# A transformer tower on one core: where in a step the attention sums of four heads are turned and gathered

### What does this kernel compute?

```python
def _longformer_attn(x, att_mask, Wq, bq, Wk, bk, Wv, bv, Wo, bo, w, gidx):
    ...
    sb_flat = sb.reshape(b, H, s, 3 * w)          # scores of a block with three blocks of keys
    ...
    sg = jnp.einsum('bhsd,bhgd->bhsg', q, kg)
    probs = jax.nn.softmax(jnp.concatenate([sg, sb_flat], axis=-1), axis=-1)
    ...
    out = jnp.einsum('bhnqk,bhnkd->bhnqd', pb, vb).reshape(b, H, s, dh)
    out = out + jnp.einsum('bhsg,bhgd->bhsd', pg, vg)
    sfull = jnp.einsum('bhgd,bhsd->bhgs', qg, k) + ...
    og = jnp.einsum('bhgs,bhsd->bhgd', jax.nn.softmax(sfull, axis=-1), v)
    out = out.at[:, :, g].set(og)
    return out.transpose(0, 2, 1, 3).reshape(b, s, d) @ Wo.T + bo
...
for l in range(L):
    a = _longformer_attn(x, att_mask, Wq[l], ..., W, G_IDX)
    x = _ln(x + a, g1[l], beta1[l])
    h = jax.nn.relu(x @ W1[l].T + b1[l]) @ W2[l].T + b2[l]
    x = _ln(x + h, g2[l], beta2[l])
```

### What was edited?

In every step that holds `rows`, TensorE issues the four transposes ahead of the step's dense pieces, where they came behind them; VectorE runs `gather` ahead of the step's dense pieces likewise. The other engines' programs, the instructions themselves and their data are the same.

```diff
             for g in STEPS:
-                for m, p in items(g):
-                    pieces(m, p)
                 quad = quad_at(g, OUT_ROWS)
                 if quad is not None:
                     pe.wait_ge(o_free, quad + 1)
@@ TensorE
                     for t in range(NT):
                         mm = pe.transpose(bank[:, t * P:t * P + P], oT[:, quad % 2, t * P:t * P + P], ident[:, :])
                     dense.filled(mm, ("rows", quad))
+                for m, p in items(g):
+                    pieces(m, p)
                 if g == LAG_T:
```

### What did one profiled run look like?

How to read it: one execution, slowest core, us unless ns; L and a number is a source line. 1 busy time by engine, 2 the same in 40 slices (tenths; PEclk the granted TensorE clock), 3 DMA queues, 4 the chain that set the end, 5 groups by cost and what they waited for, 6 DMA issues and landing times. The chain is left out here.

```text
span 2216.6 us, 39247 instructions
## 1 busy us (share of the span) xinstructions
PE 1930.3 (87%) x11961; PEld 1292.4 (58%) x11961; DVE 1335.1 (60%) x4492; ACT 882.6 (40%) x1964; POOL 790.8 (36%) x1118
## 2 busy tenths in 40 slices
PE   6689999999999999999988768888787279999976
PEld 4235555555555555555554546566555169999973
DVE  2345655666556665566653646867765547777757
ACT  2144444444444444443433224656453123333334
POOL 0012322333223331233321221225667735555556
PEclk7588999999999999999987866988766689999995
DMA  6433442234422444224400224532221477777653
GB/s 161 77 53 47 74 73 55 38 56 73 74 52 48 73 73 74 51 39 59 73 21 14 64 68 88 109 68 60 52 62 38 131 248 230 230 233 226 197 162 124
DMA packets 118724, 207.72 MB, mean 94 GB/s; under 512 B 25396, under 2 KB 51510, under 8 KB 117992
## 3 DMA queue, kind: packets, MB, share of 16 engines
q1 hardware_dynamic: 105000, 183.86, 37.7%
q0 software_dynamic: 10176, 17.09, 2.3%
q10 hardware_dynamic: 3344, 4.26, 0.7%
HBM read 147.63 MB, written 64.66 MB: 96 GB/s over the span
## 5 line engine op out<-in xcount | busy, mean ns | idle before, releaser
L973 DVE CUSTOM_DVE_ANT_0 tower_masked<-seam_sbank,tower_band 128x258 f32<-128x258 f32 (+1 forms) x768 | 346.3, 488 | 154.6 <-PE seam_sbank L593 144.9
L2322 POOL DMA_INDIRECT scratch_yt<-experts_y,experts_rows x190 | 185.8, 978 | 180.8 <-DVE experts_y L2464 150.0
L865 ACT ACTIVATE seam_probT<-seam_tbank 128x384 f32<-128x384 f32 (+1 forms) x384 | 146.9, 434 | 247.5 <-PE seam_tbank L544 246.0
L757 POOL TENSOR_TENSOR tower_glob<-tower_vglob,tower_pglob 128x136 f32<-128x136 f32 x96 | 39.8, 415 | 482.2 <-DVE x L996 277.1
L865 ACT ACTIVATE tower_probT<-seam_tbank 128x384 f32<-128x384 f32 (+1 forms) x384 | 146.4, 433 | 161.2 <-PE seam_tbank L544 159.1
L514 PE MATMUL seam_dbank<-tower_oxT,tower_w 96*128 96x512 f32 x384 | 193.7, 628 | 8.3 <-ACT tower_oxT L902 7.0
L593 PE MATMUL seam_sbank<-seam_k_st,seam_q_st 49*128 49x258 f32 (+1 forms) x768 | 165.5, 425 | 32.6 <-DVE tower_negmax L973 19.0
L2380 PE MATMUL experts_ybank<-experts_w,experts_hid 128*128 128x128 f32 x1520 | 185.1, 275 | 0.0
L2368 PE MATMUL experts_hbank<-experts_zT,experts_w 128*128 128x256 f32 x760 | 181.7, 382 | 1.6 <-ACT experts_zT L2404 1.6
L2380 PEld LDWEIGHTS experts_ybank<-experts_w,experts_hid 128*128 128x128 f32 x1520 | 177.2, 192 | 0.1
L2417 ACT ACTIVATE experts_hid<-experts_hbank,experts_w 128x256 f32<-128x256 f32 x190 | 79.9, 471 | 205.6 <-PE experts_hbank L2368 205.6
(11 more groups left out here) (338 smaller groups left out, 3758.1 us busy)
## 6 DMA issues: line engine op xcount, KB each, us to landing
experts_w<-ew SPq DMA_DIRECT2D x95, 578.0 KB, 4.6
scratch_qk<-seam_qk SPq DMA_DIRECT2D x64, 384.0 KB, 3.6
seam_q_st<-scratch_qk SPq DMA_DIRECT2D x96, 192.0 KB, 8.8
seam_k_st<-scratch_qk SPq DMA_DIRECT2D x96, 192.0 KB, 12.0
experts_rows<-scratch_zs SPq DMA_DIRECT2D x95, 132.0 KB
scratch_kq<-seam_qk SPq DMA_DIRECT2D x8, 1024.0 KB, 4.5
experts_res<-scratch_yt SPq DMA_DIRECT2D x8, 1024.0 KB, 6.8
seam_q_st<-scratch_kq SPq DMA_DIRECT2D x48, 128.0 KB, 4.3
```

The source lines that it names most:

```text
L865: turned.copied(act.activation(probT[slot(u, e)][:, 0:n], bank[:, 0:n], ACT.Exp), ("t", u, e))
L973: scores.copied(dve.tensor_tensor_reduce(masked[:, group % 2, e, at:at + width(i)], bank[:, 0:width(i)], band[:, BAND_AT[i]:BAND_AT[i] + w ...
L2322: pool.indirect_dma_start(out=a["yt"], out_offset=bass.IndirectOffsetOnAxis(ap=rows[q % ZB][:, h, E:E + 1].bitcast(U32), axis=0), in_=y[q ...
```

### What were the times without the change?

| | |
|---|---|
| time, median of 3 runs | 2227.81 us (2219.63 to 2230.09) |
| profiled execution, its time and its span | 2218.41 us, 2216.6 us |
| TensorE matmul busy | 1930.3 us, 87% |
| VectorE busy | 1335.1 us, 60% |
| ScalarE busy | 882.6 us, 40% |
| TensorE matmul busy from 60 to 1190 us | 1060.65 of 1130 us, granted clock 0.95 |

### Did it help?

The kernel needs nearly the same time, 0.46% less.

| | before | with the change |
|---|---|---|
| median | 2227.53 us (2212.32 to 2232.68, 14 runs) | 2214.81 us (2203.15 to 2224.15, 14 runs) |
| ratio | 1 | 0.9954, 95% interval 0.9936 to 0.9972 |
| profiled execution, its time and span | 2218.41 us, 2216.6 us | 2218.15 us, 2216.3 us |
| TensorE / VectorE / ScalarE busy | 1930.3 / 1335.1 / 882.6 us | 1933.5 / 1344.3 / 881.5 us |

The account below looks back on a forecast made before the run. TensorE was taken as the tower's limit, its queue almost gapless. Terms -0.3 - 0.3 - 0.4 + 0.15 = -0.85 us per item, about -13 us over 15 to 16 items, less 2 held back: -11 us, 2217 us, range 2206 to 2228.

Parts of the forecast that it names:

- the three places: Three of an item's 24 steps, where transposes meet a dense piece: global token's scores, query projection, turn of the normalised rows.
- the two losses: Scores' exponential and probabilities slip 0.43 us, so next masks wait; normalised rows turned 0.43 us later, up projection waits 0.15 us more.
- The step with the global token's scores: Turn of x stops waiting 0.93 us for the gather, but late probabilities delay the next masks; 0.3 us per item kept.
- The waits for maxima: VectorE is free earlier, so part of 19.0 us goes: 0.3 us after the scores step, 0.4 after the query projection, per item.
- The second term: Waits for maxima after the query projection: 0.4 us less per item, because VectorE is free earlier beside it.
- The up projection: Where normalised rows are turned, they come 0.43 us later, so its wait (7.0 us in 15) grows by 0.15 us per item.
- waits that move: Allowance over the whole program: 2 us taken off about -13 us, giving -11 us.
- way to be slower: Late exponential and turned rows each cost 0.43 us, no maxima wait goes: +13 us, 2241 us; chance of slower 0.05.

### Why was the prediction right, and what in it was off?

The main cause of the outcome: with the transposes and the gather ahead of the dense pieces, VectorE's gather and the maxima behind it leave VectorE's queue early enough that TensorE no longer waits for them in three places of each item (0.93, 0.30 and 0.25 us in the trace before, none of them after), and two other waits, smaller in sum, come in exchange (0.63 us, and 0.15 us more of one that was there). An item of the tower (one of its 16 passes, a sequence in a layer) takes 68.52 us at full clock instead of 69.48 (ten items, 685.2 against 694.8 us). The whole program is 0.46% faster (ratio 0.9954, 0.9936 to 0.9972).

**The forecast of about 11 us less, 2217 us, inside 2206 to 2228.** Measured: 2214.81 us against 2227.53. It was right in direction and size, and in the three places and the two losses; that the size fits so well is in part luck, as said under the sum. Its chance of over 0.5% (0.47) stood against one of within 0.5% (0.48); the ratio came out just within.

**The step with the global token's scores.** The forecast was that the turn of x no longer waits 0.93 us for the gather, but that the scores' exponential and the probabilities behind it, late by 0.43 us in ScalarE's queue, make the next masks wait, so that 0.3 us is kept. Measured: the first wait goes (14.5 us in all to 2.1), a wait of the masks of 0.63 us comes, and the two steps up to the next masks take 0.11 + 0.19 = 0.30 us less. The slip itself measured 0.40 us: with TensorE's order alone changed, the turn's wait grew from 0.93 to 1.33 us. That the second wait is ScalarE's order is shown: with the exponential put behind the next probabilities the masks wait for nothing and most items take 67.93 us instead of 68.3. The Trainium skill, page "PSUM — Partial Sum Buffer", section "Engine vs sequencer instructions", says that the queues of ScalarE, VectorE and GpSimdE are strictly first in, first out; the traces agree: with the exponential ahead, the probabilities start only as it ends (658.30 us, behind an exponential that began at 657.63 and took 0.69), 1.00 us after the first of the turned scores that they read; with it behind, they start 0.37 us after these (658.09 and 657.72 us).

**The waits for maxima.** The forecast was 0.3 us less two steps after the scores and 0.4 us less behind the query projection. Measured: 0.37 us and 0.23 + 0.33 = 0.56 us. The second term was the one that was mis-sized, and its reason covers only a part: the wait for maxima behind the projection had 0.25 us, less than the 0.4 forecast of it. The rest lies mainly ahead of the projection, which the forecast does not name: before, TensorE stood idle there for 0.17 us, until after ScalarE's copy of the turned x, and now the transposes fill that time. (The profile names no releaser for these 0.17 us; that the copy is what they waited for is an inference.) So 0.4 came near by luck. With the query step alone reordered, an item is 0.55 us shorter.

**The up projection.** The forecast was 0.15 us more, because the normalised rows are turned later. Measured: 0.16 us in that step (3.53 to 3.69), the wait 0.43 to 0.58 us; with the step of this turn alone reordered, most items take 0.2 us more, so it is a loss within the gain.

**The sum.** The forecast was 0.85 us an item, with 2 us of 13 held back for waits that move. Measured: 0.96 us, and the three places add up without moving anything (-0.65, -0.55, +0.2 with each alone). 15 items at 0.96 us are 14.4 us, and the program gained about 10 (6 to 14; the medians say 12.7). So an item gained a little more than forecast, the program a little less than its items, and the forecast of 11 came near because 2 us were held back. The reason given for that was wrong: inside the tower nothing moved. In so far the fit is luck.

**Where the rest went** stays open, and as 14.4 us lies at the edge of the interval, it may be noise. In the two profiled executions the ten items have 9.6 us less, but the tower's end (from 1011 and 997 us on) takes 221 us instead of 213, at a granted clock of 0.89 instead of 0.92, and the rest of the program, which the change does not touch, 998 us instead of 992:

```profile
1011.00:1224.00 213.00, 194.01 (x1185) 113.17 (x1185) 117.58 (x436) 82.43 (x208) 60.79 (x100) 0.92 0.22 39
1224.00:2216.00 992.00, 804.57 (x5212) 639.75 (x5209) 652.51 (x1987) 398.77 (x747) 480.40 (x534) 0.82 0.47 133
```

```profile
997.00:1218.00 221.00, 202.81 (x1194) 118.00 (x1191) 121.42 (x440) 83.42 (x211) 60.51 (x100) 0.89 0.22 39
1218.00:2216.00 998.00, 806.88 (x5213) 641.95 (x5211) 651.98 (x1987) 398.33 (x747) 480.43 (x534) 0.82 0.46 132
```

(Before, then after; a stretch, its length, busy time with instructions of TensorE's matmuls and weight loads, VectorE, ScalarE and GpSimdE, granted clock, DMA share, GB/s.) The 221 us belong to this one execution: in the traces of the six other kernels the last three items, from gather to gather, take 211 to 215 us, and 214 in the one that has the whole change with the exponential later as well. What follows the last gather takes 991 to 999 us over all eight traces; the three above 995 (996, 998 and 999) are the three with the scores step reordered in both queues, and one trace of each can't say whether that is more than chance. Over the timed runs, time and mean granted clock go together, about 1.6 us for each 0.001. The mean clock was 0.8848 in 25 runs of before, 0.8833 in 10 each with the scores step or the query step alone, 0.8802 in 10 with the change and the exponential later, all taken together, and 0.8835 in 14 with the change, taken at another time. Fitted to one clock, the change has a gain of 11.8 us over before, and with the exponential later 16.0. So the shorter towers went with a lower mean clock. Some 0.0008 of the drop is arithmetic, since 15 us of full clock are gone. That the shorter tower causes the rest of it was not tried, and it may be chance.

**Both queues had to be changed.** With TensorE's order alone, the transposes come early but the gather still stands behind a reduction that has become later: the turn of x waits 1.33 us instead of 0.93, the items in which the clock held take 70.0 us, and the program took 2236.02 us beside 2225.25. With VectorE's order alone, the gather stands first but its transposes come last: the turn of x still waits 0.93 us, an item takes 71.60 us, and the program took 2245.76 us (one run each). In both, a part of the loss is the granted clock, which the last section tells. The forecast's way to be slower (the late exponential and the late turned rows at full cost, and no wait for maxima gone) did not come with the whole change: both waits for maxima went, and the step with the scores kept 0.30 us.

### What carries over to other kernels?

When a result goes from one engine to a second and back, put its instructions ahead of independent work in both queues, or in neither: either half alone made this kernel's items longer (70.0 and 71.6 us, against 69.3 before and 68.3 with both). Then look at what the work that was passed over feeds: here its exponential kept its place in ScalarE's queue and took two thirds of the gain at that place, and moving it one step later removed that wait. Judge a change this small by the length of one item of the loop in the trace, at one granted clock; the whole time, with single runs of these kernels from 2203 to 2240 us, can't tell the parts apart.

### What did the runs show of the hardware that was not expected?

With VectorE's order alone, TensorE's waits of 0.93, 0.81 and 0.19 us in one step came with a fall of the granted clock to its lower level (1.2 of 2.4 GHz) once in each item: 34.1 us at half clock in items 3 to 12, where before had none, and eight matmuls behind these waits took 2.73 us instead of 1.47. So an item lost 1.2 us more than its waits were expected to cost.

A single wait at the same place, the turn of x, can do it too, but not each time. With TensorE's order alone it is 1.33 us, and the clock fell in five of ten items. At 0.92 or 0.93 us, the clock fell in none of ten items before the change, in one of ten with the query step alone reordered, and in one of ten with the normalised rows' step alone. With the change, the masks' wait of 0.63 us that came in exchange went with no fall in ten items. The turn of x in the item with the fall, in the trace with the query step alone:

```profile
591.82 1.93 PE L424 MATMUL seam_dbank<-sh_ident,x 128*96 128x128 f32 x8 [0.92 <-DVE x L1007]
```

The same eight matmuls take 1.08 us at full clock, and that item took 70.03 us where its neighbours took 68.8. Why a wait does it in one item and not in the next, these runs do not show. The Trainium skill, page "TensorE: Matmul & The Clock Gate", section "HAM oscillation — how this bites in real kernels", describes matmul groups that start at the low clock again and again because TensorE waits between them for a DMA; the trace with VectorE's order alone agrees as to the pattern, with the waits for VectorE and ScalarE above in place of the DMA.
